# Three- and four-tile batches alternate, dense work in other cycles, and work carried across the loop's seam

## The edit

The batches of a loop group have 3, 4, 3 and 4 gathered tiles instead of 4, 3, 3 and 4, so that their dense tiles are those of batches 0 and 2. The first four stages of the next group's batch 1 run in the last four cycles (52 to 55) of a group, in place of the first four of that group. Dense lists, copies, softmax, turns, sets and bursts are placed by tables written out: in a loop group the sets lie in cycles 13 to 28 and 37 to 52 (before: 22 to 53), the dense softmax in 12 and 36 (before: 20 and 36), the turns in 12 and 36 (before: 21 and 37). The scaling and summing of a group's last slots and the finishing of its last tile run in the first cycle of the next group; the adding of the bursts' sum ends in cycle 54 (before: 55), in the tail in 60 (before: 63). Dense outputs of the loop groups are stored to a DRAM buffer, from which twelve DMAs place them in cycle 50 of the tail. The diff, with blank lines and plain renamings left out:

```diff
@@ -45,12 +45,10 @@
 QUAD = 4
 QUADS = BATCH // QUAD
-SIZES = (4, 3, 3, 4)
-DENSE = (1, 2)
-GTILES = sum(SIZES)
+GTILES = 14
 GSLOTS = GTILES * PH
 LISTS = QUAD * TILES * CHUNKS
-GROUP = len(DENSE) * P
+GROUP = 2 * P
 BURSTS = NKEY // 2
 SETS = P // 4
 STAGED = 16
@@ -58,26 +56,29 @@
 assert GSLOTS % RING == 0 and LISTS % 2 == 0
-DENSE_LISTS = {14: (0, 0), 15: (0, 1), 18: (0, 2), 19: (0, 3), 30: (1, 0), 31: (1, 1), 34: (1, 2), 35: (1, 3)}
-DENSE_COPY = {12: 0, 24: 1}
-DENSE_SOFT = {20: 0, 36: 1}
-PREP = {21: 0, 37: 1}
-FIRST_SCATTER = 22
-LAST_SCATTER = FIRST_SCATTER + len(DENSE) * SETS // 2
 class Plan:
-    def __init__(self, dense, last):
-        self.dense, self.last = dense, last
-        sizes = (TILES,) * QUAD if last else SIZES
+    def __init__(self, sizes, ahead=0, dense=(), copies=(), listing=(), soft=(), turns=(), scatter=(),
+                 bursts=((), ()), end=None, last=False):
+        self.sizes, self.ahead, self.dense, self.last, self.end = sizes, ahead, dense, last, end
+        self.burst = end is not None
         self.tiles = [(b, i) for b in range(QUAD) for i in range(sizes[b])]
         self.cycles = len(self.tiles) * CHUNKS
         self.slots = len(self.tiles) * PH
         starts = [CHUNKS * sum(sizes[:b]) for b in range(QUAD + 1)]
         self.front = {starts[b] - TILES * CHUNKS + st: (b, st)
-                      for b in range(1, QUAD if last else QUAD + 1) for st in range(STAGES)}
+                      for b in range(1, QUAD if last else QUAD + 1) for st in range(STAGES)
+                      if b > 1 or st >= ahead}
+        if not last:
+            self.front.update({self.cycles - AHEAD + st: (QUAD + 1, st) for st in range(AHEAD)})
+        self.copies, self.soft = dict(zip(copies, range(2))), dict(zip(soft, range(2)))
         self.lists, self.extra, place = {}, {}, 0
         for c in range(self.cycles):
@@ -85,35 +86,24 @@
             if g < len(self.tiles) or not last:
                 self.lists[c] = (self.tiles[g] if g < len(self.tiles) else (QUAD, 0)) + (g, c % CHUNKS, place)
                 place += 1
-            if not last and c in DENSE_LISTS:
-                self.extra[c] = DENSE_LISTS[c] + (place,)
+            if c in listing:
+                i = listing.index(c)
+                self.extra[c] = (i // CHUNKS, i % CHUNKS, place)
                 place += 1
-        self.first, self.second = {}, {}
-        if not last:
-            for c in range(FIRST_SCATTER, LAST_SCATTER):
-                self.first[c] = ("sets", 2 * (c - FIRST_SCATTER))
-            for c, d in PREP.items():
-                self.second[c] = ("turn", d)
-        if dense:
+        self.first = {c: ("sets", 2 * i) for i, c in enumerate(scatter)}
+        self.second = {c: ("turn", i) for i, c in enumerate(turns)}
+        if self.burst:
             i = 0
-            for c in range(self.cycles - 1):
-                busy = c in self.first
-                if not busy and i < BURSTS:
-                    self.first[c] = ("burst", i)
-                    i += 1
-                if c not in self.second and i < BURSTS and self.may_second(c, busy):
-                    self.second[c] = ("burst", i)
-                    i += 1
-            for c in range(self.cycles - 2, self.cycles):
-                if c not in self.first and i < BURSTS:
-                    self.first[c] = ("burst", i)
-                    i += 1
-            assert i == BURSTS
-            self.end = self.cycles - 1
-            assert self.end not in self.first and self.end not in self.second
-            self.first[self.end] = ("end", 0)
+            for c in range(self.cycles):
+                for place, at_place in ((self.first, bursts[0]), (self.second, bursts[1])):
+                    if c in at_place and i < BURSTS:
+                        assert c not in place and (c < end if place is self.first else c < end)
+                        place[c] = ("burst", i)
+                        i += 1
+            assert i == BURSTS and end not in self.first and end not in self.second
+            self.first[end] = ("end", 0)
         self.held, holder = {}, None
         for c in range(self.cycles):
@@ -123,10 +113,24 @@
                     self.held[piece] = holder
                     holder = (piece[0], piece[1] + 1)
-    def may_second(self, c, busy):
-        if self.last:
-            return c not in self.front and c < self.cycles - 4
-        return c % 2 == 0 or c < FIRST_SCATTER or c in (39, 51, 53)
+    def soft_place(self, c):
+        return c // CHUNKS + sum(x < c for x in self.soft)
+PLACED = 50
+AHEAD = 4
+HEAD = dict(sizes=(4, 3, 3, 4), dense=(1, 2), copies=(12, 24), listing=(14, 15, 18, 19, 30, 31, 34, 35),
+            soft=(20, 36), turns=(21, 37), scatter=tuple(range(22, 54)))
+BODY = dict(sizes=(3, 4, 3, 4), ahead=AHEAD, dense=(0, 2), copies=(0, 24), listing=(7, 8, 10, 11, 28, 30, 32, 35),
+            soft=(12, 36), turns=(12, 36), scatter=tuple(range(13, 29)) + tuple(range(37, 53)), end=54,
+            bursts=(tuple(range(13)) + tuple(range(29, 37)) + (53,),
+                    tuple(range(12)) + (13, 15, 17, 19, 20, 21, 22, 23, 24, 25, 27, 29, 30, 33, 34, 35)
+                    + (37, 38, 39, 40, 41, 43, 45, 47, 48, 49, 50, 51, 52, 53)))
+TAIL = dict(sizes=(4, 4, 4, 4), ahead=AHEAD, last=True, end=60,
+            bursts=(tuple(range(60)), tuple(range(8, 16)) + tuple(range(28, 32)) + tuple(range(44, 60))))
 class Count:
@@ -264,6 +268,7 @@
         hot_a = sb("hot_a", [P, 2, 4, NKEY])
         hot_b = sb("hot_b", [P, 2, 2, NKEY])
         staged = sb("staged", [P, NKEY, STAGED])
+        dense_d = nc.dram_tensor("dense_d", (QUADS - 2, 2, P, DIM), F32, kind="Internal").ap()
         masks_d = nc.dram_tensor("masks_d", (QUADS - 1, P, GROUP // STAGED, NKEY, STAGED), F32, kind="Internal").ap()
...
@@ -382,17 +387,27 @@
                     load_mask(q, (i + 3) // 2)
             def store_set(q, u):
-                sp.wait_ge(set_copied, at(5, q * (len(DENSE) * SETS) + 4 * (u + 1)))
+                sp.wait_ge(set_copied, at(5, q * (2 * SETS) + 4 * (u + 1)))
                 sp.dma_start(masks_d[at(0, q), :, u, :, :], staged[:, :, :]).then_inc(set_stored, 16)
-            def store_end(q):
+            def store_end(q, plan):
                 sp.wait_ge(end_copied, at(6, q))
-                for d, b in enumerate(DENSE):
-                    sp.dma_start(out[at(0, (q - 1) * QUAD + b), (TILES - 1) * P:TILES * P, :], dense_out[:, d, :])\
-                      .then_inc(end_stored, 16)
+                for d in range(2):
+                    if plan.last:
+                        dst = out[(q - 1) * QUAD + body_plan.dense[d], (TILES - 1) * P:TILES * P, :]
+                    else:
+                        dst = dense_d[at(0, q - 1), d, :, :]
+                    sp.dma_start(dst, dense_out[:, d, :]).then_inc(end_stored, 16)
+            def place_ends():
+                sp.wait_ge(end_stored, 16 * 2 * (QUADS - 2))
+                for g in range(QUADS - 2):
+                    for d, b in enumerate((body_plan if g else head_plan).dense):
+                        sp.dma_start(out[g * QUAD + b, (TILES - 1) * P:TILES * P, :], dense_d[g, d, :, :])\
+                          .then_inc(end_placed, 16)
             def moves(q, plan):
-                if plan.dense:
+                if plan.burst:
                     sp.wait_ge(set_stored, at(7, q * (16 * GROUP // STAGED)))
                     for i in range(2):
                         load_experts(q, i)
@@ -410,11 +425,14 @@
                             load_next(q, i)
                         if kind == "sets" and i % 4 == 2:
                             store_set(q, i // 4)
-                    if c and c % CHUNKS == 0:
+                        if kind == "end":
+                            store_end(q, plan)
+                    if c % CHUNKS == 0 and (c or plan.burst):
                         store(q, plan, c // CHUNKS - 1)
-                store(q, plan, len(plan.tiles) - 1)
-                if plan.dense:
-                    store_end(q)
+                    if plan.last and c == PLACED:
+                        place_ends()
+                if plan.last:
+                    store(q, plan, len(plan.tiles) - 1)
             load(1)
             moves(0, head_plan)
@@ -423,7 +441,8 @@
             moves(QUADS - 1, tail_plan)
             for s in out_free:
                 sp.wait_ge(s, 16 * ((QUADS - 1) * GTILES + QUAD * TILES) // 2)
-            sp.wait_ge(end_stored, 16 * len(DENSE) * (QUADS - 1))
+            sp.wait_ge(end_stored, 16 * 2 * (QUADS - 1))
+            sp.wait_ge(end_placed, 16 * 2 * (QUADS - 2))
         @block.gpsimd
         def _(pool):
...
@@ -753,6 +772,7 @@
                 m = q * QUAD + b if b is not None else None
                 k = LN_AT.get(st)
+                begun = c > 0 or plan.burst
                 late = st in (ATTN_AT, ATTN_AT + 1)
                 if late:
                     sum_rows(q, 2 * c - 2)
```

(89 more changed lines are left out.)

## What the kernel has to compute

```python
h = _L0_tok_ref(x, ...)                                   # embedding, 8 ConvNeXt blocks, layer norm
h = h + _L0_attn_ref(_layernorm(h, axis=-1), ...)         # linear attention
# the expert layer, on q_tok = _layernorm(h), 128 wide
sub_scores = jnp.einsum('nhcf,hcef->nhce', qh, keys)
s, idx = jax.lax.top_k(sub_scores, K)                     # 8 of 128, twice, per head
best_s, best_pos = jax.lax.top_k(all_scores, K)           # 8 of the 64 sums
indices = jnp.take_along_axis(all_idx, best_pos, axis=-1)
w_down = w_down_embed[indices]                            # rows of 128 floats
w_up = w_up_embed[indices]
x = jax.nn.gelu(jnp.einsum('nd,nhkd->nhk', q_tok, w_down))
vals = x * jax.nn.softmax(best_s, axis=-1)
out = jnp.einsum('nhk,nhkd->nd', vals, w_up)              # added to h
```

## The kernel as it stood

| | before |
|---|---|
| median of 3 executions | 9757.63 us (9756.41 to 9761.86) |
| profiled execution | 9753.52 us, span 9751.7 us |
| TensorE matmul (PE) busy | 7856.7 us, 81% |
| VectorE (DVE) busy | 7261.4 us, 74% |
| ScalarE (ACT) busy | 5574.9 us, 57% |
| GpSimd (POOL) busy | 7142.1 us, 73% |
| granted TensorE clock, mean | 0.871 of full |

### Its profile

How to read it: one execution, slowest core, us unless ns; L and a number is a source line. 1 busy time by engine, 2 the same in 40 slices (tenths; PEclk the granted TensorE clock), 3 DMA queues, 4 the chain that set the end, 5 groups by cost and what they waited for, 6 DMA issues and landing times.

```text
span 9751.7 us, 144097 instructions
## 1 busy us (share of the span) xinstructions
PE 7856.7 (81%) x31102; PEld 5652.2 (58%) x31102; DVE 7261.4 (74%) x38149; ACT 5574.9 (57%) x10056; POOL 7142.1 (73%) x7318
## 2 busy tenths in 40 slices
PE   8878768888788788887888877888778888778752
PEld 6556546656566565665666655666546666446530
DVE  3677767788777877788777887778877788766664
ACT  3555546656566566665665655666556666556542
POOL 0777777777777777777777777777777777777777
PEclk8889879989899898898899988999889998889875
DMA  1334445444554445544455444554445544444543
GB/s 32 105 105 131 135 137 154 137 138 146 152 151 139 137 144 156 149 140 142 145 152 145 140 143 141 155 149 137 146 144 153 140 138 150 143 135 131 138 135 100
DMA packets 982813, 1338.69 MB, mean 137 GB/s; under 512 B 598929, under 2 KB 730386, under 8 KB 967186
## 3 DMA queue, kind: packets, MB, share of 16 engines
q0 software_dynamic: 350208, 956.77, 34.1%
q1 hardware_dynamic: 631698, 372.24, 13.4%
HBM read 1202.62 MB, written 125.83 MB: 136 GB/s over the span
## 4 chain that ended last, share of the span: by engine, by line
POOL 40%; PE 28%; issue 16%; DVE 12%; ACT 4%; DMA 1%; POOLq 0%; DVEq 0%; ACTq 0%; SPq 0%
POOL ring L467 40%; PE bank_a L539 4%; PE bank_c L539 3%; DVE ring L1356 3%; PE bank_u L660 2%; PE bank_d L699 2%; PE bank_c L571 2%; PE bank_s L626 2%; PE bank_a L580 2%; PE bank_b L580 1%; PE bank_b L551 1%; PE bank_d L681 1%; PE bank_d L689 1%; PE bank_a L571 1%; PE bank_b L560 1%
## 5 line engine op out<-in xcount | busy, mean ns | idle before, releaser
L467 POOL DMA_INDIRECT ring<-in_experts,expert x7296 | 7139.6, 979 | 2594.1 <-issue 2400.9
L1356 DVE CUSTOM_DVE_ANT_0 ring<-ring,tok 128x128 f32<-128x128 f32 x7296 | 1618.6, 286 | 578.6 <-DMA ring<-in_experts,expert 559.5
L660 PE MATMUL bank_u<-ring,ident 128*128 128x512 f32 x1824 | 1095.7, 692 | 199.6 <-ACT ring L926 141.0
L926 ACT ACTIVATE ring<-ring,val 128x128 f32<-128x128 f32 x3648 | 1148.0, 390 | 77.4 <-DVE val L1370 77.4
L917 ACT ACTIVATE gelu<-dot 128x16 f32<-128x16 f32 x456 | 98.5, 216 | 1482.3 <-DVE dot L1356 1481.1
L1379 DVE SCALAR_TENSOR_TENSOR acc<-ring,val,acc 128x128 f32<-128x128 f32 x3192 | 902.6, 345 | 12.2
L539 PE MATMUL bank_a<-h,dw 128*128 128x256 f32 x3584 | 882.0, 399 | 0.1
L681 PE MATMUL bank_d<-dense_q,down 128*128 128x256 f32 x1792 | 587.6, 458 | 349.4 <-DVE dense_acc L1313 264.4
L539 PE MATMUL bank_c<-h,dw 128*128 128x256 f32 x3584 | 815.9, 378 | 0.0
L699 PE MATMUL bank_d<-hot_a,hot_b 128*128 128x256 f32 x1792 | 578.7, 453 | 286.0 <-DVE hot_b L1289 240.7
L949 ACT ACTIVATE staged<-bank_d 128x512 f32<-128x512 f32 x448 | 467.2, 1043 | 561.2 <-PE bank_d L699 553.9
(11 more groups left out here) (200 smaller groups left out, 15345.7 us busy)
## 6 DMA issues: line engine op xcount, KB each, us to landing
ring<-in_experts,expert POOLq DMA_INDIRECT x7296
masks_d<-staged SPq DMA_DIRECT2D x112, 1024.0 KB, 4.7
mask<-masks_d SPq DMA_DIRECT2D x224, 512.0 KB
down<-in_down_t SPq DMA_DIRECT2D x448, 128.0 KB
up<-in_up_b SPq DMA_DIRECT2D x448, 128.0 KB
out<-outt SPq DMA_DIRECT2D x114, 64.0 KB
xin<-in_x SPq DMA_DIRECT2D x32, 200.0 KB
w<-in_w SPq DMA_DIRECT2D x2, 1536.0 KB
```

The source lines that it names most:

```text
L467: pool.indirect_dma_start(ring[:, slot % RING, k, :], None, t["experts"], bass.IndirectOffsetOnAxis(ap=expert[:, g % 2, col:col + 1], axis=0),
L660: mm(bank_u[:, :].rearrange("p (k d) -> p k d", d=DIM), ident[:, :], ring[:, slot % RING, ON_DVE:TOPK, DIM:2 * DIM], start=(head == 0), st ...
L926: last = activate(up_row, up_row, ACT.Copy, scale=val[:, pair % 2, col:col + 1])
L1356: last = v.tensor_tensor_reduce(ring[:, r, k, 0:DIM], ring[:, r, k, 0:DIM], tok[:, g % 2, 0:DIM], 1.0, 0.0, ALU.mult, ALU.add, d[:, col:co ...
```

## On the chip

Change in run time: -1.4%.

| | before | changed |
|---|---|---|
| median | 9757.02 us (9750.41 to 9761.86, 4 runs) | 9624.9 us (9615.39 to 9629.3, 4 runs) |
| ratio, 95% interval | | 0.9863 [0.9851, 0.9875] |
| span of the profiled execution | 9751.7 us | 9623.4 us |
| PE / DVE / POOL busy | 7856.7 / 7261.4 / 7142.1 us | 7877.8 / 7246.3 / 7146.5 us |

The account below looks back on a forecast made before the run. The prediction took GpSimd's gathers to bound the kernel, with only its waits to be won: 9757.6 us less 75 us gives 9683 us. It forecast 9685 us, between 9630 and 9760.

Parts of the forecast that it names:

- GpSimd's gathers bound the kernel, and only its waits can be won: Whole kernel: 7296 gathers with their steps need about 9330 of the 9752 us span; only GpSimd's waits in between can shrink.
- 161.9 us of waits, all for TensorE's sum: GpSimd's waits between gathers: 161.9 us, all for TensorE's sum to free a ring slot; winning all would give 9596 us.
- About half of it is saved, 75 us: GpSimd's waits for ring slots: about half of the 161.9 us counted as saved, 75 us, and nothing else.
- VectorE holds the sums up: Fourth loop pass, last of cycles 36 to 39: VectorE, busy 20.11 of 21.00 us, delays TensorE's sums, TensorE busy 11.49.
- The first dense softmax and turn behind four free cycles, the sets out of cycle 36: Loop group: these moves relieve the long waits of 6.33, 6.90 and 3.69 us; part of the 75 us, no own size.
- VectorE's stop at the seam costs nothing itself: Seam between loop groups: the change removes VectorE's stop, which costs nothing because GpSimd goes on through it.
- The other side, 9820 us: VectorE falls behind in cycles 37 to 41 and 19 to 25; six passes each lose 10 us more; slower 0.12.

## Afterwards

### Why the direction was right and the size was not

**The main cause.** The kernel is 132 us faster because GpSimd, whose 7296 gathers bound it, waits less for free slots of the ring: over its regular step of 0.3 us ahead of every gather it waited 151.4 us before and 18.7 us after. Its whole idle time fell by 131.2 us, the span by 128.3. The slots came late because the engines that use up the rows fell behind in cycles that hold a front stage together with a dense list: such a cycle took 26 to 28 us, one with the same kind of front stage and no list 20, and the gathers of a cycle take 20.5. The cycle of a front's stage 9 took 25 to 28 us too, without a list, before and after. The batch order gives four cycles without a front ahead of that stretch, the tables put three of the first four lists there, and the sets are parted. Measured one by one, against 9757.0 us before: the order alone took 9700.4 us, the order and the carry with the dense work in its old cycles 9694.2 us, the whole change 9624.9 us. That the lists make the lag is read from cycles with and without one in the same traces; no run moved the lists alone.

**"GpSimd's gathers bound the kernel, and only its waits can be won": right.** The 7296 gathers took 7144.0 us after and 7139.6 before, and no other term moved by over 5 us.

**"161.9 us of waits, all for TensorE's sum": right in kind, loosely read.** The row of GpSimd's waits for TensorE counts the regular 0.3 us step in each of its 110 waits, and leaves out waits for VectorE, the list of experts above all (17.8 us). What could be won was 151 us, for 9606 us at best.

**"About half of it is saved, 75 us": the step that failed.** The prediction took half of GpSimd's waits as saved; 133 of the 151 us were, 88%. The half was a guess at how much of the old trouble the new cycles 37 to 41 and 19 to 25 would make again. They did not: cycles 19 to 22 took 19.3, 21.5, 28.1 and 24.9 us, but began with a lag of 6.0 us in place of 30.0, and the ring takes up to some 35. (The lag is the time from the end of a cycle's last gather to ScalarE's gelu of that cycle's dots.) Cycles 37 to 39 took 13.7 to 15.5 us, and with two bursts more and the turn gone the five cycles 37 to 41 were 0.9 us longer (82.3 against 81.4). A wait does not shrink in proportion to the lag; it goes away altogether once the peak of the lag stays under what the ring can take. The mean peak fell from 35.6 to 17.9 us in the first half of a pass and from 40.1 to 30.6 in the second. There three passes peaked at 34.0, 35.2 and 35.3 us and waited 5.4, 6.3 and 7.0 us; three peaked at 26.0, 26.0 and 27.6 us and waited for nothing. Why the passes differ is open. The range's lower end, 9630 us, was missed by 5 us for that reason.

**"VectorE holds the sums up": wrong for all but one wait.** It was read from a window in which VectorE was busy 20.11 of 21.00 us and TensorE 11.49, around a wait of 3.69 us ahead of a gather of cycle 39. For that wait it was right: with one VectorE compare left out of nearly every set, 1.37 us in every cycle with sets, the waits ahead of cycle 39 fell from 3.5 to 0.4 us a pass. But those ahead of cycle 37 stayed (6.9 and 7.6 us), and GpSimd still waited 145.3 us in all. The window lies where the front is absent and cycles take 14 to 16 us, faster than the gathers: there VectorE works off the lag that was made before. The ring holds three and a half cycles of rows, so a wait is owed by a sum of some four cycles earlier: when GpSimd waited 6.90 us ahead of a gather of cycle 37, the engines that empty the ring were in cycle 34, a front cycle with a list, and not among the sets, softmax and turn of 36 to 39 that the prediction named. The stretch that made the first lag, six cycles of 24.4 us, had TensorE busy 93%. The chain of waits there leaves TensorE for 5.4 us in one cycle, by the scores of a dense list that need VectorE's top-8 of the list before; TensorE was idle for 3.4 of them and took 1.7 us longer for the next half of a convolution, at a granted clock of 0.66 of full (in part at 1.2 GHz) where it had 1.00 one cycle earlier. In two of the four list cycles of that stretch TensorE was busy throughout. It is the two in turn, not VectorE alone.

**"The first dense softmax and turn behind four free cycles, the sets out of cycle 36": right as a place, too small a part.** The fronts' run of 36 cycles and the one of 12 became two of 24, and the four cycles without a front ahead of the second took lists and still ran in 73.1 us, where their gathers need 82. Moving all the dense work within the new order was worth some 70 us. With the sets of both dense tiles alone put together again, in cycles 21 to 52, the kernel took 9672.0 us, so some 47 us of it are the sets' places. The rest belongs to lists, softmax, turns and the bursts' second places together; they were not parted further. What the sets' places relieve, TensorE or VectorE, stays open as well: with the sets in cycles 21 to 36 the twelve cycles from 24 on took 272.8 us in place of 263.7, in an execution 22 us above the median.

**"VectorE's stop at the seam costs nothing itself": right before, not after.** The carry alone gave a ratio of 1.0001 [0.9991, 1.001]. Taken out of the changed kernel, it cost some 15 to 20 us (9640.4 us). The stop is the same; before, the lag it leaves was gone by cycle 4, while in the changed order a front runs across the seam and the 3.7 us more of lag are still there in cycle 35, behind which GpSimd waits.

**The other side, 9820 us**, had each pass lose 10 us more than before. Each lost 23 to 28 us before; in the changed kernel none lost more than 7.0 us, and three of six lost nothing.

### What to carry to other kernels

Where one engine feeds a ring and others empty it, plot the lag of the emptying engines, not their busy share: the busiest window can be the one that catches up, and the cause lies a ring's depth earlier. Place slack so that every peak of the lag stays under what the ring can take; the wait then vanishes altogether. Slack where there is no lag to work off buys nothing: here the lag's mean never fell below some 3.6 us. A small stop is free or not according to whether anything behind it lets the lag go before the next peak.

### What the hardware showed beside this

A gather is longer while VectorE runs some of its instructions. In the six loop passes before, gathers with VectorE idle all along took 0.948 us on average (417 of them), those that overlap the compare which makes `hot_a` 1.053 us (479), those that overlap the mask multiply on `gate` 1.062 us (529). Where a gather overlaps one kind of instruction alone, it took 1.072 us beside that multiply (58) and 0.948 us beside the addition to `dense_acc`, which has one of its inputs in PSUM (119). Leaving out 372 of the compares for `hot_a` took 74.9 us off the gathers, 0.20 us for each, with GpSimd's waits as before; the gathers that overlap the compares for `hot_b`, which come right behind, fell from 1.076 to 0.969 us.

The Trainium skill, "SBUF — State Buffer", section "Who interferes with whom", says that a VectorE instruction with two SBUF inputs contends with a GpSimd instruction that reads SBUF. The compare (it reads `key_iota` and `col_a`) and the gather (it reads its indices) are such a pair, and this trace agrees in direction for it and for the multiply. It does not for the compare that makes `hit`, which has two SBUF inputs too: gathers that overlap it took 0.956 us (560). The same section infers that descriptor generation is spared by a `tensor_tensor`; the gathers beside the compare and the multiply, both of that kind, are longer here, and the measurement decides. That the port is the reason was not tried apart.

The same sum moved between kernels with the same instructions, from 7102.1 us (order and carry with the old places) to 7156.3 us (sets together). Why is open, and with such shifts the 0.20 us for each compare is rough. The waits alone do not give the span of such a kernel: of the 114.3 us of idle time that the old places add, 41.9 us came back in shorter gathers.
